# Attention block with a gated feed-forward layer on eight cores: one set of 64x32 matmuls for values and denominators, sums of wi's rows behind the first values, new order of loads

### Which function is being tuned?

```python
def xattn(h, ctx, mask):                       # 16 heads of 16, keys and values from 64 rows of ctx
    q, k, v = heads(h @ Wq.T + bq), heads(ctx @ Wk.T + bk), heads(ctx @ Wv.T + bv)
    scores = (q / 4) @ k.T + (1 - mask) * -10000
    return join(softmax(scores) @ v)
def ffn(h):                                    # 8 experts, low rank 4, one chosen for each row
    e = argmax(h @ gate_W.T + gate_b)
    return relu(h @ wi_W.T + wi_b + (h @ A[e].T) @ B[e].T) @ wo_W.T + wo_b
x = x + tanh(g_xattn) * xattn(layernorm(x), ctx, mask)      # x: 16 x 512 x 256, ctx: 16 x 64 x 256
x = x + tanh(g_ffn) * ffn(layernorm(x))                     # hidden 1024
```

### What does the change do?

- **Values and denominators.** `vv` gets 32 columns for each head: its 16 values, a one, and zeros. `values` is now 16 matmuls of 64 rows by 32 columns by 256, one for each head, the two row halves writing to two banks. `denominators`, `sums_out` and `turn_sums` go, with their constants. ACT copies two banks (`cT` doubled), `turn_context` has 8 transposes where it had 4, and the result takes two banks; `attended` reads every head's 16 values and its denominator there.
- **Sums of wi's rows** run once, behind `turn_x1(0)`, as 8 matmuls of 32 columns by 256 in four column groups, and ACT copies four pieces. `gate(0)` now waits for these copies.
- **Loads.** All on SP: x0, pack, x1, keys, x2, wq, wv, bias of wo, bias of v, mask (two halves), wi (two), x3, low-rank rows, wo.
- **Keys by head** on POOL: 4 instead of 8 masked copies of the high part, 2 instead of 8 of the low part, as rows of 32 or 64 are all that a matmul reads.
- **Mask in `scores_for_max`**: for units 0 and 1 one 128-row matmul of high and low part.
- **Order**: x of units 0 and 1 is turned, then both units' `queries` and all four tiles of `scores_for_max` follow; many smaller moves further on, and banks are renumbered.

```diff
-            keys(0)
-            keys(1)
             turn_x(0)
+            keys(0)
+            keys(1)
+            turn_x(1)
             batch_values()
             queries(0)
-            weight_sums(0)
+            queries(1)
             scores_for_max(0, 0, 1)
-            turn_x(1)
-            weight_sums(1)
-            queries(1)
+            scores_for_max(1, 0, 1)
             turn_max(0)
...
             values(0)
-            denominators(0)
             turn_context(0)
-            turn_sums(0)
+            values(1)
             turn_x(2)
-            denominators(1)
-            values(1)
-            turn_sums(1)
             turn_context(1)
             turn_x1(0)
-            hidden_base(0, 0)
+            weight_sums()
             gate(0, 0, 1)
-            hidden_base(0, 2)
+            hidden_base(0, 0, 2, 4)
             queries(2)
...
 # values(a), for g, for i:
-                        last = pe.matmul(ctxT_ps(a)[i * PR:(i + 1) * PR, g * T:(g + 1) * T],
-                                         vv[:, by_batch(a), g * PT + i, :, :].rearrange("p h v -> p (h v)"), pT[:, a % 2, i, g, :], start=True, stop=True)
+                        for h in range(2):
+                            r = slice(h * SK, (h + 1) * SK)
+                            last = pe.matmul(ctxT_ps(a, h)[i * PR:(i + 1) * PR, g * T:(g + 1) * T], vv[r, by_batch(a), g * PT + i, :],
+                                             pT[r, a % 2, i, g, :], start=True, stop=True)
...
 # weight_sums
-                    last = pe.matmul(w_ps[c][3 * PR:P, :], ones32[:, :], wi_raw[:, k, c * 512:(c + 1) * 512], start=k == 0, stop=k == KT - 1)
+                    for i in range(PT):
+                        last = pe.matmul(w_ps[i * PR:(i + 1) * PR, :], ones32[:, :], wi_raw[:, k, i * T:(i + 1) * T], start=k == 0, stop=k == KT - 1)
...
 # ACT, behind split_queries(0) and bias_again(1)
+            split_queries(1)
             wi_high(0)
             wi_high(1)
-            weight_sums(1)
-            split_queries(1)
             maxima_rows(0)
...
+            context_out(0, 0, 1)
+            probabilities(1, 3)
+            context_out(1, 0, 1)
+            split_x(2)
+            split_x1(0)
+            weight_sums()
+            wo_high(0)
+            wo_high(1)
+            normalize_x(3)
             lowrank_weight()
...
             split_queries(2)
...
 # DVE
             split_x(0)
+            split_x(1)
             values_bias()
+            values_out()
             keys_low(0)
+            bias_low(0, early_cols)
             keys_low(1)
-            bias_low(0, early_cols)
             split_queries(0)
-            values_out()
             maxima(0, 0)
-            statistics_x(2)
-            split_x(1)
+            split_queries(1)
             maxima(0, 1, 2, 3)
-            split_queries(1)
             maxima(1, 0, 1, 2, 3)
```

More of the change, by code:

```diff
@@ L263, in _ @@
-            sp.dma_start(wv_raw[:, :, :], wvT.rearrange("p (k n) -> p k n", k=KT)).then_inc(v_in, DMA)
+            load_pack()
             load_x(1)
[L265 to L269, removed]
@@ L270, in _ @@
-            load_x(2)
-            sp.dma_start(wob_b[:, :], wo_b.partition_broadcast(P)).then_inc(wob_in, DMA)
-            load_x(3)
-            for f in range(U):
-                for t in range(NT):
-                    store(f, t)
+            load_keys()
+            load_x(2)
+            load_query_weights()
+            load_value_weights()
+            load_output_bias()
+            load_value_bias()
+            load_mask(0)
+            load_mask(1)
+            load_wi(0)
+            load_wi(1)
@@ L314, in clear, with keys_by_head @@
                 pool.memset(gb_b[:, :], 0.0).then_inc(clear_done, 1)
[L316 to L320, removed]
+            def keys_by_head(dst, keys, mask, n):
+                shape = [P, KT, n, SK]
+                return pool.tensor_tensor(dst, keys.bitcast(F32).unsqueeze(2).to_broadcast(shape), mask.unsqueeze(1).unsqueeze(3).to_broadcast(shape), ALU.mult)
             def keys_high(b):
-                for g in range(KT):
-                    pool.wait_ge(kh_done, g + 1)
-                    keys_by_head(km[:, b, g, :, :], kh[:, g, b, :]).then_inc(km_done, 1)
+                pool.wait_ge(kh_done, KT)
+                keys_by_head(km[:, b, :, :, :], kh[:, :, b, :], of_four[:, :], HT // 2).then_inc(km_done, 1)
             def keys_low(b):
                 pool.wait_ge(kl_done, KT)
-                keys_by_head(kml[:, b, :, :, :], kl[:, :, b, :]).then_inc(kml_done, 1)
+                keys_by_head(kml[:, b, :, :, :], kl[:, :, b, :], of_two[:, :], 2).then_inc(kml_done, 1)
             def wi_low(k):
@@ L495, in probabilities, with context_out @@
                     act.activation(pT[:, a % 2, i, :, :], pairs_of(score_ps(a, i)), ACT.Exp).then_inc(pT_done.sem, 1)
-            def context_out(a):
-                pv_full.wait(act, a)
-                act.activation(cT[:, :, :], pairs_of(ctxT_ps(a)), ACT.Copy).then_inc(cT_done.sem, 1)
+            def context_out(a, *halves):
+                for h in halves:
+                    pv_full.wait(act, a, h)
+                    act.activation(cT[:, h, :, :], pairs_of(ctxT_ps(a, h)), ACT.Copy).then_inc(cT_done.sem, 1)
             def split_x1(a):
@@ L650, in scores_for_max @@
                         ql_done.wait(pe, u)
-                    for a, mask in ((0, bT), (1, bT2)):
-                        r = slice(a * SK, (a + 1) * SK)
-                        pe.matmul(smax_ps(u, NT * t + a)[:, :], mask[r, cols(u, t)], both[r, 0, :].unsqueeze(1).to_broadcast([SK, HT, SK]),
+                    for a in range(2):
+                        r = slice(0, P) if u < PARTS else slice(a * SK, (a + 1) * SK)
+                        mask = bT2 if u >= PARTS and a == 1 else bT
+                        pe.matmul(smax_ps(u, NT * t + a)[:, :], mask[r, cols(u, t)], both[r, 0, :].unsqueeze(1).to_broadcast([r.stop - r.start, HT, SK]),
                                   start=True, stop=False)
@@ L841, in _ @@
             turn_max(1)
[L842 removed]
+            score_bias(1, 3, 0, 1, 2)
             scores(1, 0)
@@ L868, in _ @@
             hidden(0, 5, 6, 7)
+            score_bias(2, 3, 0)
             turn_max(2)
             turn_x1(1)
-            score_bias(2, 2, 0)
-            output(0, 0, 0, 1, 2, 3)
-            gate(1, 0)
-            score_bias(2, 3, 1)
-            gate(1, 1)
+            score_bias(2, 1, 2)
             scores(2, 0)
@@ L878, in _ @@
             less_maxima(2)
+            output(0, 0, 0, 1, 2, 3)
+            gate(1, 0)
             output(0, 0, 4, 5, 6, 7)
-            output(0, 1, 0, 1)
+            values(2)
+            gate(1, 1)
+            output(0, 1, 0, 1, 2, 3, 4, 5, 6, 7)
+            turn_context(2)
             turn_lowrank(1)
-            output(0, 1, 2, 3)
-            denominators(2)
-            values(2)
-            output(0, 1, 4, 5, 6, 7)
-            turn_sums(2)
-            turn_context(2)
-            hidden_base(1, 0, 2)
             turn_x(3)
-            hidden_base(1, 4)
+            hidden_base(1, 0, 2, 4)
             hidden_lowrank(1, 0)
@@ L896, in _ @@
             hidden_lowrank(1, 4)
-            hidden(1, 5, 6, 7)
+            hidden(1, 5, 6)
+            scores_for_max(3, 0, 1)
+            hidden(1, 7)
             output(1, 0, 0, 1)
-            scores_for_max(3, 0, 1)
+            turn_x1(2)
             output(1, 0, 2, 3, 4, 5)
-            turn_x1(2)
-            output(1, 0, 6, 7)
             turn_max(3)
-            score_bias(3, 2, 0)
+            score_bias(3, 3, 0, 1)
             gate(2, 0)
-            score_bias(3, 3, 1)
-            gate(2, 1)
+            score_bias(3, 2)
             scores(3, 0)
@@ L910, in _ @@
             less_maxima(3)
-            output(1, 1, 0, 1, 2, 3, 4, 5, 6, 7)
+            output(1, 0, 6, 7)
+            gate(2, 1)
+            output(1, 1, 0, 1, 2, 3)
+            hidden_base(2, 0)
             values(3)
-            denominators(3)
-            hidden_base(2, 0)
-            turn_sums(3)
+            output(1, 1, 4, 5)
             turn_lowrank(2)
+            output(1, 1, 6, 7)
             turn_context(3)
@@ L1151, in _ @@
             routing(0)
+            lowrank_low()
             split_queries(2)
```

351 lines of the change are left out of this document (172 added, 179 removed).

### Where does the old version spend its time?

One profiled execution on the slowest core, in us unless ns is written; L12 is line 12 of the kernel. 1 busy time (PEld: TensorE's weight loads), 2 busy tenths in 40 slices (PEclk: granted clock), 3 DMA queues, 4 the chain that ended last, 5 costly groups with the idle time before them and its releaser, 6 DMA issues.

```text
span 120.8 us, 2491 instructions; the slowest of 8 cores (115.8 to 120.8 us)
## 1 busy us (share of the span) xinstructions
PE 109.1 (90%) x983; PEld 92.7 (77%) x983; DVE 70.0 (58%) x189; ACT 46.3 (38%) x85; POOL 41.4 (34%) x91
## 2 busy tenths in 40 slices
PE   5678549999999499999999999999999999999991
PEld 4376414476665399798997999998979999999990
DVE  5435991969949847485282292793705774705411
ACT  4047850885782930433252115503531331024100
POOL 7716890399940795460400014004000280000000
PEclk9999995999999855999999999999999999999998
DMA  3998994007100000000001010001001000011011
GB/s 85 202 291 139 228 220 141 22 8 266 81 0 5 3 0 0 0 5 0 0 5 43 0 43 5 0 0 38 11 0 43 3 5 0 0 43 39 4 49 43
DMA packets 3224, 6.27 MB, mean 52 GB/s; under 512 B 486, under 2 KB 1766, under 8 KB 3084
## 3 DMA queue, kind: packets, MB, share of 16 engines
q1 hardware_dynamic: 3068, 5.05, 16.5%
q10 hardware_dynamic: 144, 1.05, 2.4%
HBM read 5.05 MB, written 1.05 MB: 50 GB/s over the span
## 4 chain that ended last, share of the span: by engine, by line
PE 79%; DMA 10%; SPq 4%; DVE 3%; ACT 1%; issue 1%; DVEq 0%
DMA wi_raw<-wiT 10%; PE ps L786 7%; PE ps L814 7%; PE ps L787 6%; PE ps L788 6%; PE ps L816 6%; PE ps L815 6%; PE ps L678 4%; PE ps L796 3%; PE ps L711 3%; PE ps L602 3%; PE ps L722 3%; PE ps L689 3%; PE ps L653 3%; PE ps L607 2%; PE ps L669 2%
## 5 line engine op out<-in xcount | busy, mean ns | idle before, releaser
L786 PE MATMUL ps<-x1h,wi 128*128 128x256 f32 x64 | 19.4, 303 | 1.7 <-DVE x1l L1077 1.7
L814 PE MATMUL ps<-wo,hh 128*128 128x256 f32 x64 | 18.5, 289 | 0.0
L787 PE MATMUL ps<-x1l,wi 128*128 128x256 f32 x64 | 18.4, 288 | 0.0
L788 PE MATMUL ps<-x1h,wi 128*128 128x256 f32 x64 | 18.4, 288 | 0.0
L816 PE MATMUL ps<-wo,hl 128*128 128x256 f32 x64 | 18.0, 281 | 0.0
L815 PE MATMUL ps<-wo,hh 128*128 128x256 f32 x64 | 18.0, 281 | 0.0
L512 ACT ACTIVATE hh<-ps 128x512 fp32r<-128x512 f32 x16 | 9.5, 599 | 13.1 <-PE ps L796 13.0
L786 PEld LDWEIGHTS ps<-x1h,wi 128*128 128x128 f32 x64 | 12.6, 197 | 2.4 <-DVE x1l L1077 2.0
L1111 DVE SCALAR_TENSOR_TENSOR hl<-ps,hh 128x512 fp32r<-128x512 f32 x16 | 10.6, 687 | 5.0 <-ACT hh L512 4.8
L814 PEld LDWEIGHTS ps<-wo,hh 128*128 128x128 f32 x64 | 12.1, 188 | 0.9 <-issue 0.4
L787 PEld LDWEIGHTS ps<-x1l,wi 128*128 128x128 f32 x64 | 12.7, 198 | 0.0
(11 more groups left out here) (142 smaller groups left out, 245.7 us busy)
## 6 DMA issues: line engine op xcount, KB each, us to landing
xt<-x SPq DMA_DIRECT2D x4, 256.0 KB, 10.3
wi_raw<-wiT SPq DMA_DIRECT2D x2, 512.0 KB, 11.4
wo_raw<-woT ACTq DMA_DIRECT2D x1, 1024.0 KB, 5.4
y<-x SPq DMA_DIRECT2D x8, 128.0 KB, 1.7
lb_raw<-lowT SPq DMA_DIRECT2D x1, 408.0 KB
kb_raw<-kbundle SPq DMA_DIRECT2D x1, 384.0 KB, 5.1
wq_raw<-wqT SPq DMA_DIRECT2D x1, 256.0 KB, 5.9
wv_raw<-wvT SPq DMA_DIRECT2D x1, 256.0 KB, 6.7
```

The source lines that it names most:

```text
L786: pe.matmul(out, wi[:, 0, k, c], x1h[:, f % 2, k, :], start=k == 0, stop=False)
L787: pe.matmul(out, wi[:, 0, k, c], x1l[:, f % 2, k, :], start=False, stop=False)
L788: pe.matmul(out, wi[:, 1, k, c], x1h[:, f % 2, k, :], start=False, stop=False)
L814: pe.matmul(o, hh[:, i, c], wo[:, i, 0, :], start=i == 0, stop=False)
```

### What were the times without the change?

| | us |
|---|---|
| median of 3 runs | 122.16 (121.72 to 122.62) |
| the profiled execution's own time | 122.56 |
| span of its slowest core, core 7 | 120.8 |
| spans of the eight cores | 115.8 to 120.8 |

### What did the forecast say?

PE was taken as the bound from 42.03 us on, behind earlier waits and a clock loss. Start 36.1 plus stretch 78.0 gave span 114.1; with 1.76 around it and 0.4 off for the median, 115.4 us, range 111 to 119.6.

### What happened to the run time?

Run time went down by 4.5%.

| | before | after |
|---|---|---|
| median of 4 runs | 122.34 us | 116.78 us (116.3 to 118.87) |
| profiled execution, its own time | 122.56 | 116.3 |
| span of the slowest core | 120.8 | 114.6 |

The ratio is 0.955, 95% interval 0.946 to 0.964. A second measurement of the kernel after, on another chip run, gave 118.07 against 122.12 us, ratio 0.963 (0.958 to 0.969). So it is faster by 3.7 to 4.5%, where I forecast 5.5% and 115.4 us. In the run of 118.87 us the cores of one die ran longer and at a lower clock; such runs count in the medians and not in the ratios.

A forecast was written before the change was run, and what follows sets the result against it.

The forecast's parts named there:

- Term 1: Start of the feed-forward stretch: gate(0) at 36.1 us instead of 42.03, 5.9 us earlier.
- DVE sets the pace: Front part: DVE's chain behind the bias of v covers PE's scores_for_max tiles; turn_max(0) at 21.5 us instead of 25.48.
- Rivals 1 and 3: Values set takes 1.86 us (row halves don't overlap; 117.9 us, chance 0.15) or 3.98 (column groups don't; 126.5 us, 0.07).
- Term 2: Feed-forward stretch from gate(0) to the end: 78.0 us instead of 78.77, with the 2.93 us half-speed cost unchanged.
- Rival 2: PE's clock falls twice or for longer, 118.4 us, chance 0.14; or no half-speed stretch at all, 112.5 us, chance 0.12.
- Rival 4: Front part bound by late loads, turn_max(0) no earlier than 25.5 us, nothing gained: about 121.5 us, chance 0.06.
- Parts costed at nothing: Front part: smaller masked keys and the 128-row mask matmul worth nothing by themselves, as DVE covers them.

The follow-up runs named there:

- e_wob_late: Kernel after, with the load of wo's bias issued behind x of unit 3 instead of ahead of v's bias: 116.12 us, ratio 0.946.
- c_full_rows: Kernel after, with the values and denominators matmuls over all 128 rows, zeros for the other head: 120.02 us, ratio 0.977.
- b1_sums_moved: Kernel before, with weight_sums once behind turn_x1(0) in four column groups, its copies and the low-rank weight moved accordingly: 122.53 us, ratio 1.007.
- h_filled: Kernel after, with idle matmuls in two pauses, 4 between values(0) and turn_context(0), 7 behind weight_sums: 118.31 us, ratio 0.962.
- i_both_filled: Kernel after, with wo's bias loaded behind x of unit 3, sums in bank 1 of set 0, 4 idle matmuls in each pause: 113.43 us, ratio 0.929.
- after_again: Kernel after without an edit, measured again as a base on another chip run: 118.07 us, ratio 0.963.

### Why was the prediction right, and where not?

**Where the gain is.** Both terms had the right sign, but not the right size: 4.1 us by the start of the feed-forward stretch (I had 5.9) and 2.1 within it (I had 0.8). The first is short by 1.8 us and the second better by 1.3. That they nearly cancel, so that the span came out at 114.6 for 114.1, is luck. I also followed core 7, the latest of the kernel before, and took its 5.9 us for the gain of all; the mean of the cores started 2.9 us earlier.

**Term 1, step by step.** The step that failed is the landing of the bias of v. I had a spread bias at 1.4 us and its landing at 13.7; it is 14.75 on core 7, and e_wob_late puts the price of one such load at 2 us. DVE's chain behind it went as reckoned: 15.5 was 16.7 for values_out, 1.2 later. Of wq I had the load right (9.9 us for 10.1) and the split wrong: its low part was done at 12.95, not 11.4, since ACT came to the high part only at 11.62; behind the late bias this cost nothing, and in e_wob_late it is what decides. My "DVE sets the pace" was only half right: a scores_for_max tile costs PE 1.09 us, not 1.0, and turn_max(0) stands behind four of them, from 18.32 to 22.67, so PE and DVE's maxima end together. turn_max(0) came at 22.67 for 21.5.

From there to values(0) I had 6.15 us and it took 5.71, as score_bias costs 1.13 instead of the 1.30 of the earlier trace rows. The pause for ACT's copies of unit 0, 1.13 us, is there as foreseen. The second miss is at the end: the four small copies take 1.57 us, 0.39 each, not 0.3, and the whole way from values(0) to gate(0) is 9.5 us where I had 8.45. The copies are 0.4 of this 1.06; most of the rest is turn_context, whose eight transposes take PE about 1.0 us a unit, more of it behind ACT's copies than the 0.25 I had. gate(0) at 37.89 for 36.1.

**The values set.** 1.10 us reckoned, 1.02 measured (units 1 to 3, to the start of what follows), and c_full_rows shows the cause. Rivals 1 and 3 fall with it. The 0.14 us for the change of shape compares two ends. By starts, in the kernel before, a set is 0.89 us ahead of one of its own shape and 0.98 ahead of another (PE starts 32.96, 33.85 and 34.83 on core 7), so the change is nearer 0.09.

**Term 2.** At full clock I expected 0.8 us less than core 1's 75.84, and it is 0.73. Its parts were less exact: two values sets give 1.7 us (I had 1.5), the wait at scores_for_max(2) takes 0.9, for ACT's high part, where I had 0.5 for DVE's low part, and the 0.2 for turn_context does not show. What I took as unchanged, the 2.93 us at 1.2 GHz, was the step that failed here: it is 1.6 on core 7 and nothing on cores 2 to 6. I priced the moved sums as costing nothing in their new place and left out that they work in the pause ahead of the stretch; b1_sums_moved, where they leave a pause of 0.75 us, has no half speed behind it at all. Here ACT's copies make the pause 1.80 again, and three of eight cores still fall. Rival 2 came true in its better half on the other five. In its worse half I was wrong to say that a half-speed stretch before 21 us is covered by DVE: on core 4 it cost 1.0 us.

**Rival 4** (nothing comes of it, by late loads) did not come true for the change, but b1_sums_moved shows how near it was: without the earlier x of unit 2 the moved sums give nothing.

**Parts costed at nothing.** POOL's smaller keys and the 128-row mask matmul: no run tried them alone. As turn_max(0) follows PE's four tiles of 1.09 us without a gap, the mask matmul over 128 rows is at the edge of its cover. By DVE's lines above it is not far beyond it: on core 7 DVE waits 0.16 us for the first tile and then works without a gap, with the third maximum behind 20.89 done at about 22.7, so shorter tiles could have brought turn_max(0) forward by 0.2 us at most. The smaller keys are not what freed the operation on bT: on core 7 POOL stands idle from 14.1 to 18.63 us, so even copies of the old length would have missed it at 17.48. That was in my sum, as a copy that comes at another time.

**The time.** Span 114.6 for 114.1, 0.5 us. The rest of the difference to 116.78 is that I set the median 0.4 below the profiled execution, as before, and it was 0.5 above.

### What carries over to other kernels?

Work on the bounding engine may be filling a wait, and in a new place it may fill another, by which the clock can gain. Ask, before moving it, what the engine will wait for next and in whose queue that stands: here the sums gave nothing without a load that another engine had ahead in its queue. A load that is spread over all partitions, 2 us here, belongs behind everything that is due early, and small matmuls can be split over rows as well as columns (1.86 us became 1.02). Where a short pause on TensorE can't be removed, try a filler of idle matmuls: here it kept the clock on all eight cores in all three traces. And follow more than one core before pricing a step: the slowest core of one profile need not gain what the others do.

### What was not expected?

- Putting the old sums back cost 6 to 7 us, not 4: the waits for wi were followed by TensorE at 1.2 GHz, and the eight records took 5.1 us, where four of them at full clock take 1.90.
- The slowest of eight cores decides, and in h_filled late loads made it slowest: core 0 had v's bias 2 us behind most of the others and ended 3 us behind most of them. The version in which less hangs on it (i_both_filled) has spans of 110.3 to 111.9 us, where the kernel after has 111.8 to 114.6, and its six runs lie within 0.7 us (113.08 to 113.72), where five of the six of after_again lie within 1.3 (116.95 to 118.23) and the sixth is at 119.15.
- The same sums that gave nothing in b1_sums_moved left no half-speed stretch behind the pause on any of the eight cores: a change can be worth nothing in sum and have two large parts.
